# Last chunk in two-tile halves, squares from rotated values, a shorter run of dummy products before the first scores

## The diff under test

- Chains L3 and F3 (local and FFN chain of the last chunk) become L3a, L3b, F3a, F3b, of two tiles each, with their own norms, transposes, DMAs and stores.
- The squares for the query and key norms are taken by ScalarE from the rotated values in SBUF, not from the projection in PSUM. The rotation no longer waits for a square; the norm waits for it.
- N2 is cut in three: N2 (root, keys), N3 (first half of the queries), N4 (second half). The normed values are written in place.
- k_up and v_up are loaded from the SP queue behind the first chunk of x instead of from ScalarE's; the latent transpose waits for its own load alone.
- One DMA pair of the first chunk's stacked queries is issued by ScalarE (QA).
- The products that nothing reads: `I.9 ... I.2 ... I.2 ... I.3`, `D.37`, `D.12`, `D.2` become `I.4`, `D.25`, `D.5`.
- The token orders of all engines are new; the list of fills and the count of exponentials are as before. `scores` can take a fill's key heads in two groups, but the order holds only whole ones. h_t stays one buffer.

The heart of it, with TensorE's list cut to its two ends:

```diff
 ORDER pe
-        I.9 X.G0 I.2 WD I.2 WU I.3 P0.G0 P1.G0 X.G1 D.37 K.G0 Q0.G0 Q1.G0 P0.G1 P1.G1 D.12 s s a s a K.G1 s Q0.G1 Q1.G1 s a GM
+        I.4 WD X.G0 WU P0.G0 P1.G0 X.G1 D.25 K.G0 Q0.G0 Q1.G0 P0.G1 P1.G1 D.5 s s a s a K.G1 s Q0.G1 a Q1.G1 s a GM a s T1 a
...
-        s K.L1 a s Q0.L1 a s Q1.L1 a s a s K.L2 s a Q0.L2 s a Q1.L2 s a a s a s a W.L3 a s X.L3 a P0.L3 P1.L3 s a s a s W.F1
-        a s K.L3 Q0.L3 a Q1.L3 a X.F1 H0.F1 s H1.F1 W.F2 H2.F1 s a H3.F1 s a Y0.F1 Y1.F1 s a Y2.F1 Y3.F1 a X.F2 H0.F2 H1.F2
-        H2.F2 H3.F2 W.F3 Y0.F2 Y1.F2 Y2.F2 Y3.F2 D.2 X.F3 H0.F3 H1.F3 H2.F3 H3.F3 Y0.F3 Y1.F3 Y2.F3 Y3.F3
+        X.L2 s a a s P0.L2 a s P1.L2 a s a s a K.L2 s a W.L3a Q0.L2 s a Q1.L2 X.L3a a P0.L3a W.L3b s W.F1 X.L3b s K.L3a P0.L3b
+        a Q0.L3a s a Q1.L3a s a X.F1 a H0.F1 s H1.F1 H2.F1 K.L3b H3.F1 s Q0.L3b W.F2 Q1.L3b a Y0.F1 Y1.F1 Y2.F1 a Y3.F1 s X.F2
+        H0.F2 s a H1.F2 a H2.F2 W.F3a H3.F2 W.F3b Y0.F2 Y1.F2 Y2.F2 X.F3a Y3.F2 H0.F3a X.F3b H1.F3a H0.F3b H2.F3a H1.F3b
+        H3.F3a H2.F3b Y0.F3a H3.F3b Y1.F3a Y0.F3b Y1.F3b
 ORDER act
-        M.G0 XE.G0 SQ0.G0 SQ1.G0 XE.G1 GN.G0 KE.G0 Q0E.G0 Q1E.G0 SQ0.G1 SQ1.G1 e GN.G1 e e e e WS KE.G1
+        XE.G0 M.G0 XE.G1 SQ0.G0 SQ1.G0 GN.G0 KE.G0 Q0E.G0 QA.G0 WS SQ0.G1 e SQ1.G1 e e GN.G1 e e e KE.G1 e e Q1E.G1
 ORDER dve
-        WQ.0 WDE WUE R0.G0 R1.G0 N1.G0 M.G1 N2.G0 R0.G1 R1.G1 N1.G1 N2.G1 M.G2 WQ.1 Q0E.G1 Q1E.G1 TW u T2E R0.G2 u T.L0 R1.G2
+        WDE WQ.0 WUE R0.G0 R1.G0 N1.G0 N2.G0 N3.G0 N4.G0 M.G1 Q1E.G0 R0.G1 R1.G1 WQ.1 N1.G1 N2.G1 N3.G1 N4.G1 Q0E.G1 M.G2 TW u
 sp
             load_x(0)
+            sp.dma_start(wup[:, 0:KVW], g_k_up).then_inc(up_in, 16)
+            sp.dma_start(wup[:, KVW:2 * KVW], g_v_up).then_inc(up_in, 16)
 act SQ0/SQ1
-                    act.wait_ge(filled[bank], ordinal)
-                    pj = ps[:, bank, :].rearrange("p (t f) -> p t f", f=BANK // 2)[:, :, 0:QKW]
-                    nc.scalar.activation(square[i][:, 2 * half:2 * half + 2, :], pj, ACT.Square).then_inc(read[bank], 1)
+                    act.wait_ge(rotated, ROTATED[f"R{half}.{chain}"])
+                    mine = slice(2 * half, 2 * half + 2)
+                    nc.scalar.activation(square[i][:, mine, :], rot[i][:, mine, :], ACT.Square).then_inc(squared, 1)
 dve R0/R1
                     dve.wait_ge(filled[bank], ordinal)
-
-                    dve.wait_ge(read[bank], total - 1)
 dve N1
-                    bank, _, _, total, _ = SIDE[f"P1.{chain}"]
-                    dve.wait_ge(read[bank], total)
+                    dve.wait_ge(squared, max(SQUARED[f"SQ{half}.{chain}"] for half in range(tiles // 2)))
 dve N3/N4
+                        cols, heads = slice(part * QW // 2, (part + 1) * QW // 2), HEADS // 2
+                        full = rot[i][:, 0:tiles, cols]
+                        link(normal(full, slice(part * heads, (part + 1) * heads), heads))
+                        qp = parts_q[:, 0:tiles, part * QW:(part + 1) * QW].rearrange("p t (h a d) -> p t h a d", a=2, d=HD)
+                        full = full.rearrange("p t (h d) -> p t h d", d=HD)
+                        link(nc.vector.tensor_scalar(qp[:, :, :, 0, :], full, SPLIT, -SPLIT, ALU.add, ALU.add))
+                        nc.vector.tensor_tensor(qp[:, :, :, 1, :], full, qp[:, :, :, 0, :], ALU.subtract).then_inc(q_split, 1)
 pe H
-                    ins = nc.tensor.matmul(ps[:, bank, :], w1q[:, f * P:(f + 1) * P], x_t[parity(chain, CHAINS)][:, :], start=True, stop=True)
+                    width = n_tiles(chain) * P
+                    ins = nc.tensor.matmul(ps[:, bank, 0:width], w1q[:, f * P:(f + 1) * P], x_t[parity(chain, CHAINS)][:, 0:width],
+                                           start=True, stop=True)
+def n_tiles(chain):
+    return 2 if chain[2:] else CT
+def stack_queries(queue, chain, n, r):
+    at, width = (first_tile(chain) % CT) * P, n_tiles(chain) * P
+    for h in range(2):
+        queue.dma_start(q_stack[stack_slot(chain)][r::2, 2 * n + h, at:at + width].bitcast(F32),
+                        turned_q[n][h * HALF:(h + 1) * HALF, 0:width]).then_inc(q_stacked[chain][n], 16)
```

More of the change, by code:

```diff
@@ new lines @@
+        e e e e e e e e e e e e G1.F0 e e XE.L1 e e e e SQ0.L1 e e SQ1.L1 e e GN.L1 e e e e e e e e e e e e XE.F0 e e Q0E.L1 e
+        e e e e e e e H2E.F0 e e e e e e e e e e e G2.F0 e e e e e e e XE.L2 e e e e SQ0.L2 SQ1.L2 e e GN.L2 e e KE.L2 e e
+        Q0E.L2 e e Q1E.L2 XE.L3a SQ0.L3a e GN.L3a e XE.L3b e KE.L3a G1.F1 e Q0E.L3a SQ0.L3b e e Q1E.L3a e e XE.F1 GN.L3b
+        H0E.F1 e H1E.F1 e KE.L3b H2E.F1 H3E.F1 e e G1.F2 e XE.F2 e G2.F1 e e H1E.F2 H2E.F2 H3E.F2 G1.F3a G1.F3b XE.F3a H0E.F3a
@@ L63 @@
+        B1.F0 R0.L1 u R1.L1 T.L2 N1.L1 N2.L1 N3.L1 N4.L1 KE.L1 Q1E.L1 H0E.F0 H1E.F0 u H3E.F0 A2.F0 B2.F0 WE.L2 M.L2 R0.L2
+        R1.L2 N1.L2 u N2.L2 u T.L3a N3.L2 u N4.L2 WE.L3a u M.L3a u R0.L3a T.L3b T.F1 N1.L3a WE.L3b M.L3b WE.F1 N2.L3a A1.F1
+        N3.L3a R0.L3b u N4.L3a u B1.F1 u N1.L3b u N2.L3b T.F2 N3.L3b N4.L3b Q0E.L3b WE.F2 Q1E.L3b A1.F2 u B1.F2 u A2.F1 T.F3a
+        H0E.F2 B2.F1 u u WE.F3a T.F3b A1.F3a WE.F3b A1.F3b B1.F3a B1.F3b A2.F2 H2E.F3a B2.F2 A2.F3a A2.F3b B2.F3a B2.F3b
         """,
@@ L72 @@
+        ST.F3a ST.F3b
         """,
@@ L172 @@
 RANK = rank_table()
-M_ORDER = [f"M.{ph}{c}" for ph in "GL" for c in range(CHUNKS)]
+M_ORDER = [f"M.{t.split('.')[1]}" for t in ORDER["pe"] if stage_of(t) == "X" and t[2] == "L"]
 SQUARED_ON = {t: engine for engine in ("dve", "act") for t in ORDER[engine] if stage_of(t) == "M"}
@@ L185, in side_banks @@
     table, seen, taken, i = {}, {n: 0 for n in SIDE_BANKS}, {n: 0 for n in SIDE_BANKS}, 0
-    first = ORDER["pe"].index("s")
-    last = len(ORDER["pe"]) - 1 - ORDER["pe"][::-1].index("s")
-    third = [i for i, t in enumerate(ORDER["pe"]) if t == "s"][LAST_GLOBAL]
+    issued = [i for i, t in enumerate(ORDER["pe"]) if t in ("s", "q")]
+    first, last, third = issued[0], issued[-1], issued[LAST_WIDE]
     early = {}
@@ L208, with first_tile, ffn_slot, ffn_before @@
 SIDE, EARLY_TAKEN = side_banks()
+ROTATED, SQUARED = of_kinds("dve", ("R0", "R1")), of_kinds("act", ("SQ0", "SQ1"))
 SPREAD = of_kinds("dve", ("N1", "A1", "A2"))
+def first_tile(chain):
+    return int(chain[1]) * CT + (2 if chain[2:] == "b" else 0)
+def n_tiles(chain):
+    return 2 if chain[2:] else CT
+def ffn_slot(chain):
+    return FFN_CHUNKS.index(chain[:2]) % 2, first_tile(chain) % CT
+def ffn_before(chain, n):
+    at = FFN_CHUNKS.index(chain[:2]) - n
+    return [c for c in FFN_CHAINS if at >= 0 and c[:2] == FFN_CHUNKS[at]]
+def last_projection(chain):
+    return f"P{n_tiles(chain) // 2 - 1}.{chain}"
 CHAINS = [t.split(".")[1] for t in ORDER["pe"] if stage_of(t) == "X"]
@@ L212, with stack_slot, chain_of @@
 FFN_CHAINS = [c for c in CHAINS if c[0] == "F"]
+FFN_CHUNKS = list(dict.fromkeys(c[:2] for c in FFN_CHAINS))
 O_CHAINS = [t.split(".")[1] for t in ORDER["dve"] if stage_of(t) == "T"]
-STACK_SLOT = {"G0": 0, "G1": 1, "L0": 2, "G2": 0, "L1": 3, "G3": 1, "L2": 2, "L3": 3}
-STACK_BEFORE = {"G2": "G0", "G3": "G1", "L2": "L0", "L3": "L1"}
+def stack_slot(chain):
+    return STACK_SLOT[chain[:2]]
+def chain_of(unit):
+    name = ("L" if unit.local else "G") + str(unit.chunk)
+    return name if name in PREP_CHAINS else name + "ab"[unit.part // 2]
+STACK_BEFORE = {c: [b for b in list(STACK_SLOT)[:i] if STACK_SLOT[b] == STACK_SLOT[c]] for i, c in enumerate(STACK_SLOT)}
 def fills_of(chain):
@@ L317, in squares @@
             x = (x0 if chain[0] == "G" else x1)[:, chunk_tiles(chain), :]
-            scratch = (x1 if chain[0] == "G" else square_x)[:, chunk_tiles(chain) if chain[0] == "G" else slice(0, CT), :]
-            before = [t for t in M_ORDER if chain[0] == "L" and t[2] == "L"]
+            scratch = (x1 if chain[0] == "G" else square_x)[:, chunk_tiles(chain) if chain[0] == "G" else slice(0, n_tiles(chain)), :]
+            before = M_ORDER if chain[0] == "L" else []
             n = before.index(f"M.{chain}") if before else 0
@@ L323, in squares @@
                 engine.wait_ge(x_squared[SQUARED_ON[before[n - 1]]], RANK[before[n - 1]])
-            for t in range(CT):
+            for t in range(n_tiles(chain)):
                 to, total = scratch[:, t, :], sum_sq[PREP_CHAINS.index(chain)][:, t:t + 1]
@@ L330, in squares, with ffn_tiles @@
             ins.then_inc(x_squared[name], 1)
+        def ffn_tiles(x, chain):
+            i, first = ffn_slot(chain)
+            return x[i][:, first:first + n_tiles(chain), :]
         def tiled(x):
@@ L366, in _ @@
                 c = int(chain[1])
-                b, first = c // 2, (c % 2) * CT
+                b, first, tiles = c // 2, first_tile(chain) % KT, n_tiles(chain)
                 if kind == "KD":
@@ L481, in evacuate @@
             engine.wait_ge(filled[bank], ordinal)
-            src = ps[:, bank, :]
+            width = n_tiles(chain) * P if chain else BANK
+            src = ps[:, bank, 0:width]
             more = {}
@@ L498, in evacuate @@
```

(62 more changed lines are left out.)

221 lines of the change are left out of this document (107 added, 114 removed).

## The program it belongs to

```python
h = x + attn_global(rmsnorm(x, w1))        # latent keys/values, causal over 1,024
h = h + attn_local(rmsnorm(h, w2))         # own keys/values, causal window of 32
#   both: q, k = rope(q), rope(k); q, k = q / rms(q), k / rms(k)
#         softmax(q @ k.T / sqrt(8)) @ v @ wo
x = layernorm(x + h)
x = layernorm(x + relu(x @ Wq1.T + b1) @ Wq2.T + b2)   # Wq1, Wq2 rounded to -1, 0, 1; width 512
```

## The kernel as it stood

| what | value |
|---|---|
| time, median of 3 (lowest to highest) | 287.48 us (286.07 to 288.53) |
| profiled execution: its own time, span | 287.29 us, 285.4 us |
| mean granted TensorE clock | 0.959 |
| busy: PE / ScalarE / VectorE / GpSimd | 240.4 / 203.4 / 161.3 / 75.4 us |
| 176 exponentials (L540) | 169.0 us, 1031 ns each |

### Profiler output for the unedited kernel

How to read it: one execution, slowest core, us unless ns; L and a number is a source line. 1 busy time by engine, 2 the same in 40 slices (tenths; PEclk the granted TensorE clock), 3 DMA queues, 4 the chain that set the end, 5 groups by cost and what they waited for, 6 DMA issues and landing times.

```text
span 285.4 us, 5823 instructions
## 1 busy us (share of the span) xinstructions
PE 240.4 (84%) x2120; PEld 116.9 (41%) x2120; DVE 161.3 (57%) x493; ACT 203.4 (71%) x278; POOL 75.4 (26%) x160
## 2 busy tenths in 40 slices
PE   6996688898898879959999998898978857998880
PEld 4743243442352235423443624423434433574660
DVE  0576646188044513984726064685287993657725
ACT  4212798999999998967989799999867654455120
POOL 8410454403430052074451016102610001010100
PEclk9999599999999999977999999999999996899997
DMA  7405243000070170003400010026900053001011
GB/s 185 122 0 130 57 105 82 1 2 0 13 173 2 37 172 16 2 0 78 108 2 0 2 38 0 3 62 154 205 22 2 2 136 83 0 2 37 2 37 37
DMA packets 15307, 15.08 MB, mean 53 GB/s; under 512 B 4208, under 2 KB 9648, under 8 KB 15280
## 3 DMA queue, kind: packets, MB, share of 16 engines
q1 hardware_dynamic: 14752, 14.62, 22.1%
q10 hardware_dynamic: 528, 0.09, 0.2%
HBM read 2.09 MB, written 1.05 MB: 11 GB/s over the span
## 4 chain that ended last, share of the span: by engine, by line
PE 55%; ACT 20%; issue 11%; DVE 6%; DMA 3%; SPq 3%; ACTq 1%; POOL 1%; DVEq 0%
ACT probs L540 17%; PE ps L885 15%; PE ps L892 6%; PE ps L971 5%; PE ps L855 5%; PE ps L978 4%; PE ps L948 4%; PE ps L881 3%; PE ps L908 3%; PE ps L963 3%; PE ps L837 3%; PE ps L848 3%; SPq L383 2%; DMA q_stack<-turned_q 2%; DMA wup<-in_L_attn_g_v_up 1%
## 5 line engine op out<-in xcount | busy, mean ns | idle before, releaser
L540 ACT ACTIVATE probs<-ps 128x1024 f32<-128x1024 f32 x176 | 169.0, 1031 | 30.4 <-PE ps L855 16.2
L449 POOL TENSOR_SCALAR_AFFINE_SELECT probs<-probs 128x256 f32<-128x256 f32 (+1 forms) x112 | 49.2, 454 | 92.6 <-ACT probs L540 90.9
L885 PE MATMUL ps<-probs,v_even 128*32 128x512 f32 (+3 forms) x384 | 40.9, 513 | 6.8 <-ACT probs L540 3.7
L855 PE MATMUL ps<-q_stack,k_stack_g 32*128 32x512 f32 (+3 forms) x384 | 37.1, 418 | 7.7 <-ACT probs L540 5.1
L885 PE MATMUL ps<-probs,v_odd 128*32 128x512 f32 (+3 forms) x384 | 40.0, 502 | 2.8 <-ACT probs L540 2.0
L855 PEld LDWEIGHTS ps<-q_stack,k_stack_g 32*128 32x128 f32 x384 | 16.8, 186 | 44.9 <-ACT probs L540 36.1
L671 DVE COPY v_raw<-ps 128x64 f32<-128x64 f32 x16 | 3.5, 218 | 34.9 <-ACT square L552 34.8
L619 DVE STREAM_TRANSPOSE acc_t<-ps 128x512 f32<-128x512 f32 x24 | 17.1, 711 | 10.7 <-PE ps L881 5.9
L971 PE MATMUL ps<-x_t,w1q 128*128 128x512 f32 x32 | 17.5, 662 | 2.5 <-issue 1.6
L885 PEld LDWEIGHTS ps<-probs,v_even 128*32 128x32 f32 x384 | 9.2, 109 | 19.2 <-issue 9.2
L978 PE MATMUL ps<-w2q,h_t 128*128 128x128 f32 x128 | 16.4, 281 | 0.9 <-ACT h_t L516 0.9
(11 more groups left out here) (120 smaller groups left out, 328.3 us busy)
## 6 DMA issues: line engine op xcount, KB each, us to landing
q_stack<-turned_q SPq DMA_DIRECT2D x64, 128.0 KB, 2.4
x<-in_L_attn_hidden SPq DMA_DIRECT2D x4, 256.0 KB, 4.6
k_stack_g<-turned_k SPq DMA_DIRECT2D x8, 128.0 KB, 2.4
k_stack_l<-turned_k SPq DMA_DIRECT2D x8, 128.0 KB, 2.4
out<-x SPq DMA_DIRECT2D x4, 256.0 KB, 2.3
v_shift<-v_own SPq DMA_DIRECT2D x6, 128.0 KB, 2.3
w1n<-in_L_ffn_W SPq DMA_DIRECT2D x1, 256.0 KB, 2.9
w2n<-in_L_ffn_W SPq DMA_DIRECT2D x1, 256.0 KB, 3.0
```

The source lines that it names most:

```text
L449: ins = nc.gpsimd.affine_select(out=blk, in_=blk, compare_op=ALU.is_ge, fill=0.0, base=0, pattern=[[0, len(run)], [1, P]], channel_multipl ...
L540: nc.scalar.activation(probs[step % RING][:, :, :], ps[:, bank:bank + 2, :], ACT.Exp, scale=SCALE)\
L855: ins = nc.tensor.matmul(ps[:, banks[g], at:at + width], k[rows[g], kt * P:(kt + 1) * P], q[rows[g], 2 * unit.part + h, q0:q0 + width], st ...
L885: ins = nc.tensor.matmul(ps[rows, unit.bank, q0:q0 + width], (v_even, v_odd)[h][b][:, kt, g, :], p[:, g % 2, at:at + width], start=first a ...
```

## A guess before measuring

Bounds: first chunk's serial chain, then ScalarE's exponentials, then TensorE and the last chunk's waits. 287.5 - 4 (start) - 3 (local halves) - 1.3 (last norm) = 279.2, predicted 279.5 us, 8 times in 10 between 275 and 285.

## Timing with the edit

Run time went down by 3.2%.

| | before | changed |
|---|---|---|
| time, median (lowest to highest) | 287.58 us (286.07 to 288.53, 4 runs) | 278.44 us (276.68 to 282.17, 4 runs) |
| ratio to before, 95% interval | | 0.9678 (0.9617 to 0.9739) |
| profiled execution: its own time, span | 287.29 us, 285.4 us | 279.39 us, 277.6 us |
| last exponential starts | 254.61 us | 252.84 us |
| from there to the end of the span | 30.8 us | 24.8 us |

Medians are of all runs, while a ratio compares only the runs of each kernel that lie within 1.5% of its fastest.

A forecast was written before the change was run, and what follows sets the result against it.

The forecast's parts named there:

- The last norm and store: Behind the last Y products: of 7.1 us of norm and store, about 1.3 us goes on two tiles.
- Idle time filled by half-width chains: Before F3: half-width chains fill TensorE's idle time for some 1 us, less about 1 us for more instructions.
- The start: First chunk's serial preparation, up to 28.55 us: 4 us won, carried through as ScalarE is full behind it.
- the price of an unread product: Run ahead of the key transposes: 0.232 us each, 25 products for 37, about 2.8 us less.
- ScalarE full from 30 to 215 us: Middle stretch: exponentials are the limit, ScalarE being busy 38.38 of 40 us in a stretch of it.
- The last local chain in halves: Tail, from 230 us: L3a's scores start while L3b is prepared; 3 us of 6.8 lost to idling and clock.
- the danger: L3b's DMAs 6 us behind L3a's delay the last scores: about 291 us; slower by over 1% given 0.07.
- The middle: From about 30 to 215 us: exponential count unchanged, a few small evacuations added, nothing won.

The follow-up runs named there:

- the one whose first projection took 1.54 us for 2.90: The changed kernel with 9, 2 and 3 early unread products ahead of the first projection for 4, 0 and 0; 277.21 us, ratio 0.9775.

## Review

### Why the prediction was right, and where it was not

The forecast was 279.5 us (275 to 285), and the kernel takes 278.4 us for 287.6, ratio 0.9678 (0.9617 to 0.9739). The sum came out, in part by luck: three gains were taken, 4 us at the start, 3 us from the last local chain and 1.3 us from the last norm. Only the last of them was measured at its size, the gain from the last FFN chain was put too low, and the new order of the middle was put at nothing.

In this part the kernel's 176 exponentials are numbered in order of time from 0; number 168 is the first of the last chunk of tokens, 175 the last of all.

**Main cause of the outcome.** The last FFN chain in halves of two tiles, in an order that puts other FFN work ahead of the last exponential. With this chain alone put back in one piece, its stages behind those of the chain ahead of it, the kernel took 282.5 us, ratio to before 0.9863 (0.9806 to 0.9919): 4 to 5 us of the 9 gone. The two profiles have their last exponential at 252.6 and 252.8 us; behind it 30.1 us follow with the chain whole and 24.8 us in halves. With a whole chain TensorE waits for the layer norm of all four tiles ahead of the transposes of X (1.20 us), for the copy of X (0.84) and for the last ReLU (0.87); with halves the other half's products lie in these gaps, and its idle time up to the last product falls from 4.3 to 1.7 us.

**The last norm and store, taken as 1.3 us: right.** 7.25 us followed the last FFN product before, 5.95 us after.

**Idle time filled by half-width chains, taken as 1 us that the cost of more instructions eats up: mis-sized.** From the last exponential to the last product TensorE was idle for 2.9 us in the kernel before (0.6 us of products that nothing reads counted as work), for 1.7 us in the changed one, and for 4.3 us in the changed one with the chain whole. So the halves fill 2.6 us in the order that they stand in. The other part was not in the sum at all: TensorE's work in that stretch fell from 20.6 to 17.1 us, as the new order does part of the FFN of chunks 1 and 2 earlier. With the chain whole the last products of its first layer (H) also ran at a granted clock of 0.83 (5.32 us for 3.67); whether that belongs to the whole chain was not tested. No run shows 1 us of extra cost: TensorE's 32 H products of 512 columns, 8 of which became 16 of 256, took 17.5 us together before and 17.2 us after.

**The start, taken as 4 us that carry through to the end: the step that failed, in its price and in its carrying through.** With the loads and the shorter runs of unread products alone put into the kernel before, the ratio was 0.9954 (0.9907 to 1.0000), 1.3 us and at most 2.7; by the medians of all runs it was 2.6 us. What the rest of the new start (keys first, squares from rotated values, two DMAs on ScalarE) adds was not isolated. Two things were missed. First, the price of an unread product was read off the kernel before, 0.232 us, and it is no constant: the changed kernel's run of 25 took 5.57 us in one profile and 10.84 us in another, and the first exponential came at 23.46 or at 28.33 us, for 29.08 before. Second, a lead at the start does not always arrive. Between these two profiles of one kernel it was 4.9 us at the first exponential, 3.6 at number 30, 3.0 at number 150, 1.8 at number 160 and 0.4 at the last. It shrinks where the execution with the earlier start has the lower clock, which windows of it show:

```profile
40.00:50.00 10.00, 8.73 (x88) 3.96 (x88) 2.95 (x6) 6.92 (x9) 4.46 (x11) 0.83 0.01 2
120.00:130.00 10.00, 9.16 (x92) 4.03 (x92) 8.36 (x21) 8.53 (x10) 8.28 (x16) 0.83 0.12 26
```

The other execution has 1.00 in both, and 1.00 between 210 and 220 us where this one has 0.73. The prediction had ScalarE full from 30 to 215 us, read from one stretch of 40 us. Further on there are stretches in which TensorE is full and ScalarE is not, as in this window of the kernel before, and there a low clock can take a lead away:

```profile
150.00:160.00 10.00, 10.00 (x72) 4.67 (x68) 4.90 (x13) 8.86 (x11) 1.38 (x1) 1.00 0.01 2
```

Yet the start is not free of weight. With 24 more unread products ahead of the key transposes, the changed kernel took 281.2 to 285.1 us in five runs and 291.7 to 294.6 us in five others, for 278.4 without them. In the profile of one of the longer five the first exponential came 15.2 us later and the end 12.3 us; the shorter five lie 5.5 us up, about the whole price of 24 products at 0.223 us. So most of a change at the start can reach the end, and how much does depends on where the low clock falls.

**The last local chain in halves, taken as 3 us with the clock behind it: not isolated.** The first scores of the last chunk came 6.4 us earlier (exponential 168 at 234.5 for 240.9 us), TensorE's idle time between 230 and 240 us fell from 4.4 to 0.5 us, and the clock of 0.76 behind it rose to 1.00. But the last exponential started only 1.8 us earlier, and that holds what came of the start and the middle too; from exponential 166 to the last one it took 23.5 us (23.1 in the second profile of the same kernel), for 26.2 before. The way to lose the gain had been named as the danger, DMAs of the second half that come 6 us behind the first's. They came 14 us behind, not because the queue was taken but because the second half's queries were ready only then: eight of 0.6 us out of one queue from 239.33 us for 225.25, and its scores waited until 247.01 us, ScalarE idle for 5.42 us ahead of its next exponential. TensorE waited only 1.14 us, as it had FFN products to do meanwhile, which suggests that little of this wait reached the end; no run tests it. What the halves of this chain are worth by themselves stays open: with both last chains whole the kernel took 294.5 us, but its keys then left 7.3 us later than in the kernel before.

**The middle, taken as nothing won: not isolated.** In the profile of the changed kernel whose first exponential came at 28.33 us, nearly where it was before, exponential 110 is 6.3 us earlier than before and number 166 is 1.8 us later: FFN work of the first chunk was moved from the one place to the other. The new code with the old order in all but the start and the last FFN chain took 298.7 us, so that neither the squares nor the cut norm can be priced by themselves. The tested part of the start (1.3 to 2.6 us) and the FFN halves (4 to 5 us) leave 1.5 to 4 of the 9 us to the new order, the halves of the local chain and the rest of the start; that remainder is worked out, not shown.

### What to carry to other kernels

Where the end of a kernel is a serial chain on its last chunk, cut that chunk and let the halves interleave; look first for TensorE's idle time between its stages, which is what the halves fill, and only then at the shorter last norm. Work of other chunks that is moved ahead of that chain pays only if the gaps it leaves are filled: here what follows the last exponential fell by 0.7 us with the chain whole (2.4 us without the low clock of that execution) and by 6.0 us with halves. When a change splits a chain, look when its DMAs go out of their queue and what they wait for: a half costs as many issues as a whole. And before a lead at the start is added to a sum, ask whether it survives each stretch in which TensorE's clock may fall, and profile the same kernel twice.

### What the runs showed of the hardware

TensorE can stay at its lower pace through a long unbroken run of products. With 49 products of 512 columns back to back from 9.94 us, each took 430 ns to the end, 21.08 us in all; with 25, they took 223 or 434 ns each in executions in which the run began at nearly the same time (10.01, and 9.82 to 10.13 us). 512 columns in 430 and in 223 ns are 1.19 and 2.30 columns per ns, and 1.2 GHz and 2.4 GHz are the levels these two paces stand for. The page "TensorE: Matmul & The Clock Gate" of the Trainium skill (Part 1) says that the lower clock is the default and sustained work releases it, with a point of release that varies from run to run. The run of 25 at 434 ns agrees with a varying point; the unbroken 21 us at 430 ns do not agree with a release by sustained work, and there the measurement decides.

Rows of granted clock need care at the start of a kernel. A window over the 21 us at 430 ns reads 1.00, because the trace's clock record begins only with the first grant of the full clock and what lies ahead of it counts as 1.00. That first grant stands at 35.6 us there. It stands at 9.9 us in the profile of the changed kernel with 5.57 us for the 25 products and at 25.4 us in the one with 10.84, at 12.8 us in the kernel before, and at 4.5 us in the one whose first projection took 1.54 us for 2.90. The same page warns that the recorded events of the gate have been seen to be unreliable; these first grants were not, as in each of these profiles the pace of the products changes where the grant stands. So ahead of the first grant it is the pace of a known product that tells the clock.

The other low stretches moved between executions of one program: 0.83, 0.83 and 0.73 in the windows from 40, 120 and 210 us in one, 1.00 in all three in the next.
